# A delta-rule attention and mixture-of-experts layer: row scaling and gate scaling moved to GpSimd, one masked copy moved to ScalarE, the last inverse level made in one orientation

### What is the reference?

```python
# attention: x is (8, 512, 256), H=4 heads, DK=128, DV=64
q, k, v = (x @ Wq), (x @ Wk), (x @ Wv); beta = sigmoid(x @ Wb)
# delta rule, token by token: S += k_t (beta_t (v_t - k_t^T S))^T ; o_t = q_t^T S
o = _delta_rule(q * SCALE, k / norm(k), v, beta)
o = o * jax.lax.rsqrt(jnp.mean(o * o, axis=-1, keepdims=True) + EPS) * norm_w
o = o * (g * jax.nn.sigmoid(g))
return o.reshape(b, n, H * DV) @ Wo
...
# experts: E=8, top 2, hidden 1024
x = x + _L0_attn_ref(_layernorm(x, axis=-1), ...)
x = x + _L0_ffn_ref(_layernorm(x, axis=-1), ...)
```

### What was edited?

- The second layernorm's row (`rowA`, 256 wide) is made by GpSimd right behind its scale, in place of ScalarE.
- GpSimd makes the o scale's argument, and after the root multiplies the gate by it in place; VectorE's four small operations per tile for the normalised o become one.
- At level 6 the product into X is no longer made, the copy back is of XT alone, and ScalarE in place of VectorE copies the masked product Y. It copies only the lower 64 partitions of it, without a mask.

```diff
@@ ln2_scale (GpSimd)
                 pool.tensor_scalar(r[:, 1:2], mv2[:, n % 2, 0:1], r[:, 0:1], -1.0, ALU.mult, ALU.mult).then_inc(s_rstd2, 1)
+                g = n // C
+                if g == 1:
+                    pool.wait_ge(s_spared, 16)
+                if g >= RG:
+                    pool.wait_ge(s_scat[g % RG][n % C], 32 * (g // RG))
+                done(pool, s_rstd2, n)
+                pool.tensor_scalar(rowA[:, g % RG * C + n % C, 0:D], x_s[:, n % XR, 0:D], r[:, 0:1], r[:, 1:2], ALU.mult, ALU.add).then_inc(s_xn2, 1)
@@ o_rsqrt (GpSimd)
+                done(pool, s_osq, n, 4)
+                pool.tensor_scalar(oarg[:, :], osum[:, :], (2 * A_SCALE * O_SCALE) ** 2 / DV, o_eps, ALU.mult, ALU.add).then_inc(s_oarg, 1)
                 done(pool, s_oarg, n)
-                done(pool, s_on, n - 1)
-                rsqrt(ors[:, :], oarg[:, :], H).then_inc(s_ors, 1)
+                rsqrt(ors[:, :], oarg[:, :], H).then_inc(s_rs, 1)
+                pool.wait_ge(s_rs, Scales.next())
+                done(pool, s_gs, n)
+                g = gs[:, n % RING, :, :]
+                pool.tensor_tensor(g, g, col(ors[:, :], DV), ALU.mult).then_inc(s_ors, 1)
@@ scatter (GpSimd)
+                done(pool, s_xn2, m)
@@ ScalarE: ln2 is gone, with all its calls
-                act.activation(rowA[:, g % RG * C + n % C, 0:D], x_s[:, n % XR, 0:D], ACT.Identity, bias=r[:, 1:2], scale=r[:, 0:1]).then_inc(s_xn2, 1)
@@ x_evac (ScalarE)
+                if lev == LEVELS - 1:
+                    evac(odd(XT[:, n % RING, :, :], lev), packed(p_xt[q], lev)).then_inc(s_xup[q], 1)
+                    return
@@ new on ScalarE
+            def last_y(n):
+                if not 0 <= n < T:
+                    return
+                q, lev = n % 2, LEVELS - 1
+                done(act, s_xps[1 - q], (n - 1) // 2, 6, lev)
+                done(act, s_yps[q], n // 2, 7, lev + 1)
+                low = slice(P // 2, P)
+                evac(even(Y[low, lev - 1, :, :], lev), packed(p_y[q][low], lev)).then_inc(s_ys[q], 1)
@@ ScalarE's loop
                 x_evac(i - 4, 4)
-                ln2(i - 6)
                 route_exp(i - 7)
...
                 x_evac(i - 3, 1)
+                last_y(i - 4)
                 oT_evac(i - 5)
@@ x_make (TensorE)
-                    mm(packed(p_x[q], lev)[:, h], XT[:, r, h, :], even(Y[:, lev - 1, :, :], lev)[:, h])
+                    if lev < LEVELS - 1:
+                        mm(packed(p_x[q], lev)[:, h], XT[:, r, h, :], even(Y[:, lev - 1, :, :], lev)[:, h])
@@ o_norm (VectorE); o_scale and its calls are gone
-                for h in range(H):
-                    last = dve.scalar_tensor_tensor(osq[:, h, :], p_o[:, h, :], ors[:, h:h + 1], gs[:, n % RING, h, :],
-                                                    ALU.mult, ALU.mult)
-                last.then_inc(s_on, 1)
+                dve.tensor_tensor(osq[:, :, :], p_o, gs[:, n % RING, :, :], ALU.mult).then_inc(s_on, 1)
@@ VectorE's loop
                 y_masked(i - 5, 5)
-                o_scale(i - 6)
...
                 best_logit(i - 7)
-                y_masked(i - 5, 6)
```

More of the change, by code:

```diff
@@ L1074, in _ @@
             x_evac(T - 3, 4)
-            ln2(T - 5)
             l_high(T - 2)
@@ L1079, in _ @@
             x_evac(T - 2, 1)
+            last_y(T - 3)
             oT_evac(T - 4)
@@ L1095, in _ @@
             x_evac(T - 2, 4)
-            ln2(T - 4)
             route_exp(T - 5)
@@ L1102, in _ @@
             x_evac(T - 1, 1)
+            last_y(T - 2)
             oT_evac(T - 3)
@@ L1113, in _ @@
             x_evac(T - 1, 4)
-            ln2(T - 3)
             o_square(T - 2)
@@ L1117, in _ @@
             x_evac(T - 1, 5)
+            last_y(T - 1)
             oT_evac(T - 2)
@@ L1124, in _ @@
             w_evac(T - 1)
-            ln2(T - 2)
             xT_hi(0, 0)
@@ L1133, in _ @@
             hidden(0, 0, range(1, 2))
-            ln2(T - 1)
             hidden(0, 0, range(2, 3))
@@ L1819, in state_low @@
                                          ALU.mult, ALU.subtract).then_inc(s_sl, 1)
[L1821 to L1827, removed]
             def o_norm(n):
@@ L2271, in _ @@
             y_masked(T - 2, 5)
-            o_scale(T - 3)
             level_zero(T - 1)
@@ L2278, in _ @@
             first_counts()
-            y_masked(T - 2, 6)
             next_ranked(T - 5)
@@ L2300, in _ @@
             y_masked(T - 1, 5)
-            o_scale(T - 2)
             o_norm(T - 2)
-            y_masked(T - 1, 6)
             second_exp(T - 5)
@@ L2317, in _ @@
             xT_lo(0, 0)
-            o_scale(T - 1)
             o_norm(T - 1)
```

### What did one profiled run look like?

The page is one execution under the profiler, slowest core; times in us unless marked ns, Lnnn a source line. Parts: engine busy times, 40 slices in busy tenths (PEclk is TensorE's granted clock), DMA queues, the critical chain, the costliest instruction groups (busy, mean ns, idle before and its releaser), DMA issues.

```text
span 933.3 us, 29189 instructions
## 1 busy us (share of the span) xinstructions
PE 849.4 (91%) x9822; PEld 649.5 (70%) x9823; DVE 634.0 (68%) x1843; ACT 596.1 (64%) x1615; POOL 446.6 (48%) x462
## 2 busy tenths in 40 slices
PE   3799998999989999889986989999999999999995
PEld 2577776777767777666765657777777777777773
DVE  4578898898888989889876655544445555545552
ACT  3488888888788878788776735444444555444551
POOL 3145555767676676767655552222222333222333
PEclk9799999999999999999997979999999999999998
DMA  6013222323232223323232152322223233322223
GB/s 220 1 47 84 85 64 76 98 88 104 73 102 82 92 87 98 94 81 97 66 104 90 64 140 47 50 48 42 41 47 54 47 57 51 51 46 45 46 35 34
DMA packets 50651, 67.12 MB, mean 72 GB/s; under 512 B 6464, under 2 KB 35008, under 8 KB 50528
## 3 DMA queue, kind: packets, MB, share of 16 engines
q1 hardware_dynamic: 36368, 46.45, 17.5%
q0 software_dynamic: 13344, 17.97, 11.5%
q10 hardware_dynamic: 816, 1.06, 0.3%
HBM read 41.84 MB, written 23.61 MB: 70 GB/s over the span
## 4 chain that ended last, share of the span: by engine, by line
PE 49%; ACT 3%; issue 3%; DVE 2%; POOL 0%; DMA 0%; DVEq 0%; ACTq 0%; POOLq 0%
PE ps L1159 47%; PE ps L1521 2%; ACT inverse_levels L799 1%; DVE inverse_levels L1834 1%; POOL out L779 0%; DVE inverse_levels L1784 0%; ACT kq_wvg L1066 0%; DMA out<-inverse_levels,yidx 0%; ACT kq_wvg L858 0%; PE ps L1406 0%; ACT inverse_levels L930 0%; ACT k_sq L838 0%; ACT kq_wvg L799 0%; DVE KpAT L2226 0%; ACT L1066 0%
## 5 line engine op out<-in xcount | busy, mean ns | idle before, releaser
L799 ACT ACTIVATE inverse_levels<-ps 128x512 f16<-128x512 f32 (+1 forms) x292 | 156.6, 553 | 186.5 <-PE ps L1521 140.4
L779 POOL DMA_INDIRECT out<-inverse_levels,yidx x71 | 118.8, 1673 | 261.6 <-DVE inverse_levels L2263 199.4
L1159 PE MATMUL ps<-inverse_levels,w_hi 128*128 128x256 f16 (+1 forms) x1376 | 198.1, 255 | 2.1 <-DVE inverse_levels L2220 0.8
L1159 PE MATMUL ps<-inverse_levels,w_lo 128*128 128x256 f16 (+1 forms) x688 | 168.3, 255 | 0.0
L2226 DVE SCALAR_TENSOR_TENSOR KpAT<-kq_wvg,inverse_levels 128x512 f16<-128x512 f32 (+1 forms) x144 | 98.7, 687 | 97.7 <-ACT inverse_levels L799 92.1
L1159 PE MATMUL ps<-w_s,inverse_levels 128*128 x426 | 141.2, 380 | 6.1 <-issue 3.3
L1159 PEld LDWEIGHTS ps<-inverse_levels,w_hi 128*128 x1376 | 122.7, 98 | 16.3 <-issue 3.7
L1159 PE MATMUL ps<-w_s,KpAT 128*128 x426 | 116.4, 273 | 1.7 <-issue 1.6
L1066 ACT ACTIVATE kq_wvg<-ps 128x512 f32<-128x512 f32 (+1 forms) x144 | 84.9, 590 | 51.7 <-PE ps L1159 36.1
L1784 DVE CAST_PREDICATED inverse_levels<-mask_s,ps 128x256 f16<-128x256 int8 x192 | 82.1, 428 | 22.0 <-PE ps L1159 17.3
L799 ACT ACTIVATE inverse_levels<-kq_wvg 128x512 f16<-128x512 f32 (+1 forms) x144 | 89.8, 624 | 4.5
(11 more groups left out here) (248 smaller groups left out, 1885.2 us busy)
## 6 DMA issues: line engine op xcount, KB each, us to landing
wst<-w SPq DMA_DIRECT2D x58, 256.0 KB, 3.1
inverse_levels<-eye SPq DMA_DIRECT2D x35, 256.0 KB, 5.6
x_s<-x SPq DMA_DIRECT2D x32, 128.0 KB, 2.6
out<-x_s SPq DMA_DIRECT2D x32, 128.0 KB, 1.7
x_s<-routed_rows SPq DMA_DIRECT2D x7, 260.0 KB
Lh<-routed_rows SPq DMA_DIRECT2D x7, 260.0 KB
Vp<-routed_rows SPq DMA_DIRECT2D x7, 260.0 KB
rowA<-routed_rows SPq DMA_DIRECT2D x7, 260.0 KB
```

Of the source, the lines that this page charges most:

```text
L779: pool.indirect_dma_start(out=out, out_offset=bass.IndirectOffsetOnAxis(ap=yidx[:, q, a:a + 1], axis=0), in_=yrow[:, q % 2, a, :], in_offs ...
L799: return act.activation(dst, src, ACT.Copy, scale=scale)
L1159: return pe.matmul(dst, lhsT, rhs, start=start, stop=stop, **kw)
```

### How fast was the old version?

| | us in the span, or ns of one |
|---|---|
| TensorE (PE) busy | 849.4 (91%) |
| VectorE (DVE) busy | 634.0 (68%) |
| ScalarE (ACT) busy | 596.1 (64%) |
| GpSimd (POOL) busy | 446.6 (48%) |
| masked copy of a level on DVE (L1784) | 428 ns, x192 |
| reciprocal root for the o scale on POOL (`ors<-oarg`) | 1022 ns |
| o scale's argument on DVE (`oarg<-osum`) | 162 ns |
| copy of X and XT on ACT, 128x512 | 599 ns |

### What happened to the run time?

The edit cost 1.9% of the run time.

The changed kernel is slower: 951.05 us median of 8 runs (948.58 to 952.88), against 933.17 us for the kernel before in the same session (932.2 to 935.11). The ratio is 1.0189, 95% interval 1.0176 to 1.0201. The profiled execution took 948.6 us with a span of 946.8, against 935.1 and 933.3 before; so the two traces hold 13.5 us of the 17.9 us between the medians.

A forecast was written before the change was run, and what follows sets the result against it. Rings of handoffs between in-order engines, no engine alone, were taken to set a tile's 15 us. The GpSimd ring came out even, the staging ring lost; net 0.2 us a tile, some 6 us over 32 tiles, gave 938 us, range 924 to 950.

The forecast's parts named there:

- the ring through GpSimd: Attention loop, TensorE's residual product through GpSimd's operations to TensorE's transpose of o: +0.55 us against 0.6 of wait, comes out even.
- a second ring through the staging buffer: The row delays weight subtraction and the next staging load, for which ScalarE waits: +0.5 us, and +0.16 for the new copy.
- What the change frees: Per tile of the attention loop: about 1.0 us of VectorE, 0.46 of ScalarE and 0.12 of TensorE.
- What the change adds to GpSimd: About 1.5 us a tile: 0.5 for the 256-wide row, 0.3 for the argument, 0.6 for the gate.
- the sum around the ring: Ring through GpSimd: row +0.5, argument +0.1, gate +0.6, o -0.43, shorter copy -0.2, so +0.55 us.
- row +0.5: Second layernorm's row, 256 wide, made on GpSimd inside its ring: estimated to add 0.5 us a tile.
- 0.6 us of play: GpSimd's mean wait for the o scale's argument, set against the +0.55 us added to its ring.
- The argument: The o scale's argument made on GpSimd in place of VectorE and a handoff: +0.1 us in the ring.
- The copy of XT alone: Shorter copy on ScalarE at level 6, counted as -0.2 us in the ring through GpSimd.
- the forecast's 0.2 us a tile: Net slowdown expected in the attention loop, some 6 us over 32 tiles; the expert stage stays.
- The strongest way to the other side: Handoffs wait more on VectorE's queue; 1 us less there shortens the tile by 0.3 us: 923 us; faster got 0.3.

### Why the prediction had the direction right, and the size and the ring wrong

The forecast was 938 us (924 to 950), slower at 0.52; measured were 951.05, and 933.17 before. The direction was right, but for a reason that the traces do not bear out: the forecast took the ring through GpSimd to come out even, and charged the loss to a second ring through the staging buffer. The first ring made the loss, and the second one made none that shows.

**The main cause of the measured outcome.** GpSimd stands in a ring that closes once per tile: TensorE's residual product releases it, it works in order down to the o scale, VectorE makes o, TensorE transposes o and goes on to the next residual product. By the starts of its operations the change put 1.22 us more into that ring than it took out of it; some 0.5 to 0.6 us of that went into GpSimd's former wait for VectorE's argument, 0.1 us came back on TensorE's side, and the tile grew from 14.89 to 15.36 us. In the kernel after, VectorE waits for GpSimd and TensorE for VectorE at these handoffs in 19 of 20 tiles. With only the row moved to a later place on the same engine, where GpSimd idles, the kernel took 938.4 us, the ratio to the kernel before fell from 1.0189 to 1.0032 and the tile to 14.70 us; this shows that it is the place and not the amount of work.

**What the change frees.** Forecast were about 1.0 us a tile of VectorE, 0.46 of ScalarE and 0.12 of TensorE. The pages give (634.0 - 605.9) / 32 = 0.88, (596.1 - 589.2) / 32 = 0.22 and 0.11 us. ScalarE's was half of the forecast. The forecast's sum was not right in itself: 0.62 for the row and half of a 0.60 copy, less 0.38, is 0.54 and not 0.46. And both of its parts were off. The row is 0.62 us long but frees 0.47, as the kernels with it on ScalarE and on GpSimd show, (604.1 - 589.2) / 32: ScalarE's operations overlap and start about 0.5 us apart. The last level costs ScalarE 0.25 us a tile more, (604.1 - 596.1) / 32 with that part of the change alone, as the copy of XT alone still takes 389 ns against 599 for both, and the new copy takes 378. Of all that was freed, the changed kernel's loop shows the 0.43 us of o and at most 0.1 us more. With the last level's part alone the kernel took 929.79 us, ratio 0.993, so that part does pay once the ring has play.

**What the change adds to GpSimd.** Forecast were about 1.5 us a tile, though its three terms (0.5, 0.3 and 0.6) add to 1.4; (491.8 - 446.6) / 32 is 1.41. The total was right, within 0.1.

**The step that failed: the sum around the ring.** The prediction said row +0.5, argument +0.1, gate +0.6, o -0.43, shorter copy -0.2, so +0.55 us, against 0.6 us of play, and concluded that this ring came out even. Measured are row +0.74, argument +0.33, the way from root to o +0.58, o -0.43, together 1.22 us. Two of the terms were wrong in kind:
- The argument. VectorE's argument and its handoff were set off against GpSimd's. But they lay inside the 0.6 us for which GpSimd waited, and this wait was then used again as play: the same time was counted twice. Once GpSimd no longer waits there, its own 0.33 us count in full.
- The copy of XT alone. -0.2 us was put into the ring, and at most half of it shows. From the transpose of o to the start of GpSimd's next stretch it is 6.12 us after and 6.23 before, as means of 19 tiles. Whether the 0.11 us come from this copy was not tested.

The row was also short by 0.24 us, as its span was estimated and not the handoff from GpSimd to itself in front of it (0.18 us). With 1.22 in place of 0.55, less 0.6 of play and the 0.11, the same sum gives 0.5 us a tile, against 0.47 measured.

**The second ring, through the staging buffer.** The forecast took its slowdown from here: the row delays the weight subtraction, hence the next load, for which ScalarE waits ahead of its inverse copies. Instead the wait fell: ScalarE's waits for that load went from 10 to 3 and from 4.4 to 1.0 us over 20 tiles. The load does start later, but it landed sooner after its issue, in 2.7 us at the median against 3.1 before; why was not traced. So the forecast's 0.2 us a tile came from the wrong place, and was small where the first ring gave 0.47. With the wrong ring behind it, the right direction was in part luck.

**The tiles that count, and the end.** The forecast spread its cost over 32 tiles. It arose in the 20 tiles with scatters, of which GpSimd issues two per tile (1.07 us each); the time up to the 12th k scale grew by 0.8 us in all. In those early tiles GpSimd waited about 1.95 us for the argument in the kernel before, more than the ring was lengthened by:

```profile
88.22 1.02 POOL L622 TENSOR_TENSOR ors<-oarg,fc 128x4 f32<-128x4 f32 x1 [1.94 <-DVE oarg L1826]
```

Nothing was forecast for the end of the stage, which took 3.3 us more. Part of that is seen in the granted clock of the kernel after (stretch; busy us of TensorE, its weight loads, VectorE, ScalarE and GpSimd; then clock, DMA share and GB/s):

```profile
500.00:520.00 20.00, 13.30 (x169) 10.96 (x168) 11.62 (x49) 10.49 (x30) 9.79 (x15) 0.59 0.22 65
520.00:540.00 20.00, 18.81 (x132) 14.75 (x132) 10.09 (x26) 12.16 (x29) 16.13 (x18) 0.79 0.30 87
```

Before, the same stretches had a mean clock of 0.74 and 1.00. A mean of 0.59 is mostly the lower level of 1.2 GHz, in a stretch in which TensorE several times stood idle for 0.6 to 1.2 us between short groups; the first expert products then started 0.64 us apart per set of three from 523.1 to 528 us, where 0.33 is usual at the full clock. Before, this lasted from 511.3 to 514 us. How much of the 3.3 us is the clock was not isolated.

**Rivals that fell.** The strongest way to the other side was that VectorE's queue sets the loop, 923 us. With VectorE's own o scale put back the kernel got faster, from a ratio of 1.0189 to 1.0033. Nor does GpSimd's extra work slow VectorE's large operations: the products into `KpAT` and `Vp`, which read one input from PSUM, mean 681 and 411 ns before and 680 and 415 ns after. The Trainium skill, "SBUF — State Buffer", section on who interferes with whom, has VectorE and GpSimd share a port pair that one of them holds for a whole instruction in some cases; in these operations no cost of it shows. Some small routing operations, 8 or 16 of each, do change length from kernel to kernel: the one that writes `rowA` on VectorE means 173 ns before and 715 after, another (`at<-chosen,pos`) 793 before and 248 after. The five that vary most take 21.0 us together before and 18.1 after, so they do not explain the loss.

**What stays open.** The medians differ by 17.9 us and the two traces by 13.5; the profiled run after was among the fastest of its kernel, the one before the slowest of its own. Where the other 4.4 us lie was not traced. Also, with the row out of the ring the loop is faster than before the change (14.70 against 14.89 us a tile, 4 us over 20 tiles), and yet the whole is 0.3% slower; 3 us of it show from the last k scale to the end (459.1 us with the row made later, 459.6 with it back on ScalarE, against 456.3). The last level's part alone has this too: over the 20 tiles its loop is 8.3 us shorter than before the change, and its trace as a whole only 4.0 us, with 458.9 us from the last k scale to the end and 1.8 us more up to the 12th. With the o scale put back the end is as before (456.6), but the 12th k scale comes at 182.7 us in place of 179.1. So the comparison by tiles is sound for the 20 tiles alone. What sets the two stretches outside them was not tested, and each of these numbers is from one trace.

### What carries over to other kernels?

A 74% busy engine can set a loop's time. Before moving work to an engine with idle time, find where in its program the idle time lies: here about 2 us a tile lay ahead of the k scale, and one operation of 0.74 us cost nearly all of that in front of the o scale and little behind it. When a ring is summed, a wait may be used as play only once: the other engine's work that went on during that wait must not be subtracted as well. And a change of three parts should be tried in parts: here one alone made the kernel 0.7% faster, and the other two buried it.

### What did the runs show that was not expected?

An operation of GpSimd that reads the result of the one just before it costs more than its span. The 256-wide row scaling with a span of 0.55 us takes 0.74 us of its program when it stands right behind the layernorm scale that it reads. Behind an unrelated operation its start is not delayed (1.16 us from the start of the second weight subtraction, itself 1.16 us long, to the row). Two costs in one ring, 1.0% each above the same base, were 2.6% together.
